# A four-layer transformer kernel: the order of head groups and batches in its attention layer

**Profiler page.** The page is one execution under the profiler, slowest core; times in us unless marked ns, Lnnn a source line. Parts: engine busy times, 40 slices in busy tenths (PEclk is TensorE's granted clock), DMA queues, the critical chain, the costliest instruction groups (busy, mean ns, idle before and its releaser), DMA issues.

```text
span 1060.0 us, 16621 instructions
## 1 busy us (share of the span) xinstructions
PE 977.0 (92%) x5882; PEld 860.5 (81%) x5882; DVE 812.9 (77%) x1714; ACT 416.9 (39%) x1039; POOL 469.2 (44%) x619
## 2 busy tenths in 40 slices
PE   5899949989898879999999999999999999999876
PEld 4677737767676778999999999999999899999655
DVE  6767786888787678678787787787788778777676
ACT  5445533332332244334434344344333433433553
POOL 6855343353542262334443443443343343574553
PEclk9999978999999989999999999999999999999898
DMA  8356323525330100010211011011011010010002
GB/s 308 122 214 220 123 99 110 189 95 202 121 119 31 42 1 2 1 61 1 100 41 60 2 40 60 1 41 59 3 40 48 14 41 29 3 60 31 1 1 80
DMA packets 16068, 74.59 MB, mean 70 GB/s; under 512 B 2160, under 2 KB 2544, under 8 KB 12912
## 3 DMA queue, kind: packets, MB, share of 16 engines
q1 hardware_dynamic: 15984, 73.50, 19.4%
HBM read 71.39 MB, written 2.10 MB: 69 GB/s over the span
## 4 chain that ended last, share of the span: by engine, by line
PE 74%; DVE 11%; issue 7%; POOL 5%; ACT 2%; DMA 1%; ACTq 0%; DVEq 0%; POOLq 0%
PE bank L1166 19%; PE bank L1168 19%; PE bank L1167 18%; PE bank L1373 4%; PE bank L1278 3%; PE bank L1279 3%; PE bank L1410 3%; POOL x L430 1%; PE bank L1292 1%; PE bank L1293 1%; DVE stats L790 1%; POOL probs L589 1%; PE bank L1192 1%; DVE stats L805 1%; DVE sq_lo L881 1%
## 5 line engine op out<-in xcount | busy, mean ns | idle before, releaser
L589 POOL TENSOR_SCALAR probs<-probs,row_inv 128x128 f32<-128x128 f32 (+1 forms) x256 | 103.7, 427 | 139.3 <-DVE row_inv L1139 139.3
L535 POOL TENSOR_TENSOR qT<-q_by_cos,q_by_sin 128x512 f32<-128x512 f32 x64 | 82.6, 1291 | 180.9 <-DVE q_by_sin L1017 180.9
L722 ACT ACTIVATE probs<-probs,neg_max 128x128 f32<-128x128 f32 (+1 forms) x256 | 113.5, 445 | 96.0 <-DVE neg_max L1046 96.0
L1278 PE MATMUL bank<-xn_hi,f_hi 128*128 128x512 f32 x224 | 94.2, 421 | 15.6 <-DVE f_lo L919 14.2
L1012 DVE TENSOR_TENSOR q_by_cos<-bank,cos_sin_T 128x512 f32<-128x512 f32 x64 | 44.3, 692 | 68.5 <-PE bank L1168 65.9
L1279 PE MATMUL bank<-xn_lo,f_hi 128*128 128x512 f32 x224 | 92.1, 411 | 0.0
L1017 DVE TENSOR_TENSOR q_by_sin<-bank,cos_sin_T 64x512 f32<-64x512 f32 x128 | 88.2, 689 | 4.0
L708 ACT ACTIVATE pT_hi<-bank 128x512 fp32r<-128x512 f32 x96 | 57.3, 599 | 64.2 <-PE bank L1373 64.2
L1038 DVE CUSTOM_DVE_ANT_0 probs<-bank,masks 128x128 f32<-128x128 f32 (+1 forms) x256 | 78.0, 350 | 1.5 <-PE bank L1410 0.5
L1166 PE MATMUL bank<-xn_hi,qkv_even_hi 128*128 128x256 f32 x256 | 74.7, 292 | 4.7 <-DVE q_by_sin L1017 2.9
L1166 PE MATMUL bank<-xn_hi,qkv_odd_hi 128*128 128x256 f32 x256 | 74.8, 292 | 0.0
(11 more groups left out here) (166 smaller groups left out, 3174.4 us busy)
## 6 DMA issues: line engine op xcount, KB each, us to landing
f_raw<-f_w SPq DMA_DIRECT2D x42, 768.0 KB, 4.3
wo_raw<-a_wo SPq DMA_DIRECT2D x8, 1024.0 KB, 8.7
qkv_even_raw<-l_qkv SPq DMA_DIRECT2D x4, 1536.0 KB, 6.3
qkv_odd_raw<-l_qkv SPq DMA_DIRECT2D x4, 1536.0 KB, 7.2
lwo_even_raw<-l_wo SPq DMA_DIRECT2D x4, 1024.0 KB, 4.8
lwo_odd_raw<-l_wo SPq DMA_DIRECT2D x4, 1024.0 KB, 4.9
a_raw<-a_w SPq DMA_DIRECT2D x8, 320.0 KB, 7.0
x<-x_in SPq DMA_DIRECT2D x8, 256.0 KB, 4.7
```

Of the source, the lines that this page charges most:

```text
L535: nc.gpsimd.tensor_tensor(qT[:, u % 2, :, 2 * j:2 * j + 2, :].rearrange("p t h c -> p h t c"), q_by_cos[:].rearrange("p (h t c) -> p h t c ...
L589: nc.gpsimd.tensor_scalar(probs[:, c], probs[:, c], row_inv[:, j:j + 1], 1.0, ALU.mult, ALU.mult).then_inc(probs_set, 1)
L722: nc.scalar.activation(probs[:, c], probs[:, c], ACT.Exp, bias=neg_max[:, j:j + 1], scale=SCALE, accum_out=row_sum[:, j:j + 1]).then_inc(e ...
L1278: nc.tensor.matmul(o, hi, xn_hi[:, k, c], start=k == 0, stop=False)
```

**Old kernel.**

- median of 3 runs: 1059.1 us (1058.92 to 1062.98)
- profiled execution, its own time: 1061.87 us
- its span: 1060.0 us
- TensorE busy (PE): 977.0 us, 92%
- VectorE busy (DVE): 812.9 us, 77%
- GpSimd busy (POOL): 469.2 us, 44%
- ScalarE busy (ACT): 416.9 us, 39%
- chain of waits, share of PE: 74%
- chain of waits, share of DVE and of POOL: 11% and 5%
- mean granted TensorE clock: 0.972 of full

**Computes.**

```python
x = x + _layernorm(_L0_attn_ref(_layernorm(x), ...))
x = x + _layernorm(_L0_ffn_ref(_layernorm(x), ...))
x = x + _layernorm(_L1_attn_ref(_layernorm(x), wq, wk, wv, wo))
x = x + _layernorm(_L1_ffn_ref(_layernorm(x), weight_q, scale, zp, bias))

def _L1_attn_ref(x, wq, wk, wv, wo):     # 8 groups of 4 heads, 128 columns each
    q, k, v = (x @ wq), (x @ wk), (x @ wv)
    q, k = _rope(q), _rope(k)
    scores = q k^T * sm_scale            # masked to a window of 128 rows
    out = softmax(scores) v
    return out @ wo

def _L1_ffn_ref(x, weight_q, scale, zp, bias):
    return x @ ((weight_q - zp) * scale).T + bias
```

**Change tried.** The groups go in pairs, (0, 1), (2, 3) and so on; both groups of a pair do batch 0, then both do batch 1. The last slots are thus (6,0), (7,0), (6,1), (7,1), (6,2), (7,2), (6,3), (7,3). Both buffers are in use until a pair ends, so all four `qkv` bunches of the next pair's even group are split in its last slot, and those of the odd group in the slot after it; the `lwo` bunches follow, four in a slot. The even `qkv` buffer is free after slot 30 and no longer after slot 27, and `prepare_d` runs twice in slot 31 and twice in slot 32.

```diff
-SEQ = [(0, 0), (0, 1), (1, 0), (1, 1), (0, 2), (0, 3), (1, 2), (1, 3)] \
-    + [(g, b) for g in range(2, KV) for b in range(4)]
+SEQ = [(g, b) for pair in range(0, KV, 2) for b in range(4) for g in (pair, pair + 1)]
...
-QKV_AT = {6: [(2, 0), (2, 1)], 7: [(2, 2), (2, 3)]}
-LWO_AT = {1: [(1, 0), (1, 1)], 2: [(1, 2), (1, 3)]}
-for _g in range(2, KV):
-    for _b in range(4):
-        if _g + 1 < KV:
-            QKV_AT[4 * _g + _b] = [(_g + 1, _b)]
-    LWO_AT[4 * _g] = [(_g, 0), (_g, 1)]
-    LWO_AT[4 * _g + 1] = [(_g, 2), (_g, 3)]
+QKV_AT, LWO_AT = {}, {1: [(1, 0), (1, 1)], 2: [(1, 2), (1, 3)]}
+for _g in range(2, KV, 2):
+    QKV_AT[4 * _g - 1] = [(_g, k) for k in range(KT)]
+    QKV_AT[4 * _g] = [(_g + 1, k) for k in range(KT)]
+    LWO_AT[4 * _g + 1] = [(_g, h) for h in range(G)]
+    LWO_AT[4 * _g + 2] = [(_g + 1, h) for h in range(G)]
...
-            for g in range(2, KV):
+            for g in range(2, KV, 2):
                 load_qkv(g)
+                load_qkv(g + 1)
                 load_lwo(g)
+                load_lwo(g + 1)
             sync.wait_ge(q_proj, 2 * (last_slot(KV - 2) + 1))
...
-                if SLOTS - 4 <= u < SLOTS:
-                    prepare_d(u - SLOTS + 4)
+                if u in (SLOTS - 1, SLOTS):
+                    prepare_d(2 * (u - SLOTS + 1))
+                    prepare_d(2 * (u - SLOTS + 1) + 1)
...
                 if k == 3:
-                    dve.wait_ge(l_acc, TILES * (KV - 1) + t + 1)
+                    dve.wait_ge(l_acc, 2 * max(u for u in range(SLOTS) if SEQ[u][1] == t // 2) + t % 2 + 1)
```

**Forecast.** The prediction took TensorE as the limit in the attention layer and summed 1059 us before + 6 us for weight splits + 14 us for the delayed scaling at the end + 0.5 us for lower clock = 1080 us, range 1073 to 1086.

**After the run.** Change in run time: +2.0%.

The changed kernel took 1082.0 us (median of 4 runs, 1080.96 to 1082.52) against 1059.6 us before (4 runs, one more than in the table above, 1058.92 to 1062.98): ratio 1.0204, 95% interval 1.018 to 1.0227, so 22 us slower. The prediction was 1080 us.

The account below looks back on a forecast made before the run.

Parts of the forecast that it names:

- TensorE bounds the slots, and reordering wins nothing there: Attention layer: TensorE has no gap in a 20.0 us slot, and reordering heads and batches removes no product.
- Four bunches of the `qkv` weights, split by VectorE in one slot, end 1.0 us after TensorE wants the weights, at six slots: 6 us: Slots 7, 8, 15, 16, 23, 24: bunches starting 0.87 us apart on VectorE keep TensorE waiting, about 6 us in all.
- The splits of the output weights bring VectorE no more per slot than it had: VectorE in the attention slots: the moved output-weight splits are no more work per slot than now; nothing added.
- The later reciprocal of the row sums adds nothing: Attention slots: reciprocal comes 2.0 us later, but probabilities are scaled just before `turn_p(0)`, itself moved 1.0 us; nothing added.
- In slot 31 a load's landing and a second preparation come ahead of the scaling, 4.4 + 5.5 = 10 us: GpSimd, slot 31: three transfers landing, 4.4 us, and a second preparation, 5.5 us, stand before the scaling: 10 us.
- In slot 32, with two more preparations and one more landing, the delay of the scaling grows to 14 us: GpSimd, slot 32: preparations end about 1019.8, VectorE's variance was ready at 1004.8; scaling delay grows to 14 us.
- 0.5 us for lower clock: Last term of the sum, added after the tail's delay: 0.5 us for lower clock.
- The strongest way to the other side, 1057 us: Preparations fall into existing tail waits, splits under `times_wo` products, and three earlier slots lose 5.5 us GpSimd work: 1057 us.

**Why the prediction was right.**

The main cause of the 22 us is the place of `prepare_d`, the preparation of the last layer's weights, on GpSimd: two of them, with the wait for a load between them, stand ahead of the scaling of the probabilities that TensorE needs next. With that place alone put into the kernel before, it took 1075.8 us in place of 1060.1 us, and TensorE waited 13.3 us for the probabilities in slot 32 where it had waited 3.75 us; with two of the four preparations put behind the scaling in the changed kernel, the wait was 3.8 us and the time 1070.1 us. The second cause is the split of four bunches in one slot: alone it made the kernel before 1067.8 us. The two excesses, 15.7 and 7.6 us, sum to 23.3 us where both together measured 22.4 us, so nothing of weight is left for the order by pairs itself.

**TensorE bounds the slots, and reordering wins nothing there.** Right. Of the 19 steps compared that had no four bunches before them, 18 took 19.9 to 20.2 us before and after, and the last one 17.4 us both times.

**Four bunches of the `qkv` weights, split by VectorE in one slot, end 1.0 us after TensorE wants the weights, at six slots: 6 us.** Right: 6.1 us over the 25 slots compared, in six steps of 21.1 to 21.2 us. With the bunches alone moved it was 6.3 us, though the loads were early there. The reasoning can be followed in the records: VectorE took 3.56 us for four bunches, (3.56 - 0.95) / 3 = 0.87 us from one to the next. For one operation the Trainium skill, page "VectorE: DVE Perf Modes", section "The TRN2 errata", gives (N + 151) / 0.96 ns for a float32 tensor_tensor addition of N elements, by which 768 elements are an estimate of 957 ns. The trace has 950 ns, 1% less; in a run of four the next starts after 870 ns, and that is the price here.

**The splits of the output weights bring VectorE no more per slot than it had.** Not quite: four of them took 2.49 us in a slot, where one `qkv` bunch and two of them had taken 2.15 us. It cost nothing: the steps behind them are within 0.2 us of those before.

**The later reciprocal of the row sums adds nothing.** Right: the reciprocal came later behind the four bunches, but the steps that follow are as they were, and TensorE has no wait for the probabilities between 500 and 960 us.

**In slot 31 a load's landing and a second preparation come ahead of the scaling, 4.4 + 5.5 = 10 us.** Right in the mechanism, and 0.7 us too large: 4.31 us of waiting and 5.3 us of work were added (990.99 to 1000.64), of which GpSimd had spent 0.32 us waiting before, for the variance, and TensorE's wait for the probabilities grew by 9.3 us. Loading ahead removed both of GpSimd's waits for a load and brought 1082.0 down to 1072.3 us. The Trainium skill, page "DMA: Bandwidth & Descriptors", section "Rules for kernel authors", has that as a rule: issue a transfer early and wait for its semaphore late. This case agrees, with 9.7 us.

**In slot 32, with two more preparations and one more landing, the delay of the scaling grows to 14 us.** Right: 14.2 us at its start. That it came this close is in part luck. The second landing took 5.73 and not 4.4 us, against which stood the 0.7 us of slot 31 and preparations of 5.3 to 5.4 us in place of 5.5 us. And the two times from which the 14 us were taken, 1019.8 and 1004.8 us, are 15.0 us apart, with no word on the difference. In the trace, counted from the last transposition of `k`, the inverse square root came 15.1 us later and the scaling 14.2 us later, as the two inverse square roots then came one right behind the other, without the 0.91 us between them before.

**0.5 us for lower clock.** Too small; this is the term that left the sum 2 us short. The delay of 14.2 us at the first transposition of the last scaled probabilities was 14.9 us when the last layer's products began (1042.13 against 1025.05 us) and 16.4 us at the end. In the whole tail TensorE was busy for 55.9 us where it had been 52.8 us, at a granted clock of 0.80 in place of 0.89. The larger part of the missed growth, 1.5 us, is in a later batch of these products, from 1052.8 us on. Two stretches of the changed kernel show it (us; busy time of each engine, count; then granted clock, DMA share, GB/s):

```profile
1052.80:1056.40 3.60, 3.60 (x10) 2.82 (x9) 3.53 (x7) 1.86 (x3) 0.58 (x1) 0.53 0.00 0
1056.40:1060.00 3.60, 3.60 (x19) 2.90 (x19) 0.73 (x5) 0.00 (x0) 0.69 (x1) 1.00 0.00 0
```

TensorE is busy all through both, but does 10 operations in the first, most of it at the lower level of 1.2 GHz, and 19 in the second at 2.4 GHz. The kernel before ran the same products at 1.00. That the change brought about these 1.5 us is not shown: with the bunches alone moved, so with the tail as it was, the first products of that batch started 0.43 us apart too. That trace lost 1.6 us there, had come to them 1.8 us sooner, and its tail was as long as before (72.0 against 72.3 us).

**The strongest way to the other side, 1057 us.** It did not come about: neither the splits nor the preparations fell into waits that were there already. The three slots that lost a preparation gained nothing, as GpSimd had never been waited for in them.

**What to carry to other kernels.**

When one engine is gapless, a reordering is costed on the others: for every piece of work that moves, ask what stands behind it in the same engine's order, and when that is wanted. Four splits, 3.56 us in all, cost 1 us a time because only some 2.6 us were free ahead of their use. A chain of load, work, next load into one buffer costs its landings only where it stands ahead of something urgent: the same four preparations and loads cost 16 us of the tail with all four ahead of the scaling, and 1 us with two of them behind it, so work for a later layer belongs behind what feeds the current one, or its loads need a buffer more.

**What the runs showed of the hardware that was not expected.**

- The clock after a short wait is not told by the wait. In the changed kernel TensorE waited 2.36 us for the rows of the last layer, ran its transpositions and three products of 512 columns, and then eight products started 0.42 to 0.43 us apart before it went over to 0.23 us; in the kernel before the wait was 2.37 us and the products started 0.23 us apart from the second on. With the bunches alone moved, with the preparation alone moved, and with the loads early, five or six products were at 0.43 us at the same place; with the scaling first the granted clock was 1.00 there. The Trainium skill, page "TensorE: Matmul & The Clock Gate", section "Wait — 56ns, not 53.3ns?", gives 426.7 ns from start to start for 512 columns at 1.2 GHz, and the trace agrees (0.43 us). For 2.4 GHz it gives 215.7 ns; here these products in float32r are 233 ns apart, and the measurement decides.
- Three transfers of 256 KB each, issued one behind the other, had landed after 4.3 and 5.7 us in the changed kernel and after 4.6 and 5.2 us with the preparation alone moved (wait of GpSimd from the end of the work that released them). The later one was the longer in both, with nothing else of weight on the queues (0.79 MB moved in each stretch, which is these three); with the scaling first one such set had landed after 4.5 us. What sets the difference is open.
